# Third layer's attention: order of the evictions and of the value products changed

### What does this kernel compute?

```python
q = x @ Wq + bq
k = x @ Wk + bk
v = x @ Wv + bv
q, k, v = (to_heads(q), to_heads(k), to_heads(v))
scores = jnp.einsum('bdsh,bdth->bdst', q, k) / SCALE   # SCALE = 2
weights = jax.nn.softmax(scores, axis=-1)
feats = jnp.einsum('bdst,bdth->bdsh', weights, v)
feats = feats.transpose(0, 2, 1, 3).reshape(B, S, F)
return feats @ Wo + bo
```

### What was edited?

On ScalarE the two exponentials of a step follow each other. Of the four transposed evictions of a step three stay on ScalarE (both heads' first halves ahead of the exponentials, the second head's second half behind them), and the first head's second half goes to VectorE, between its two normalisations. The eviction of the attention tile, with its bias, moves to VectorE too, behind the maxima. On TensorE the value products are shifted by half a step: iteration n makes the second half of step n - 2 and the first half of step n - 1.

```diff
--- before.py
+++ after.py
@@ -2044,11 +2044,10 @@
                 if n - 1 < STEPS:
                     turn(n - 1, 0)
                 if n >= 2:
-                    values(n - 2, 0)
+                    values(n - 2, 1)
                 if n - 1 < STEPS:
                     turn(n - 1, 1)
-                if n >= 2:
-                    values(n - 2, 1)
+                    values(n - 1, 0)
                 if n >= 5 and n % 2 == 1:
                     out((n - 5) // 2)
                 if n == STEPS + 1:
@@ -2067,21 +2066,12 @@
                 act.activation(probs[:, b, :], S[b], ACT.Exp, bias=nmax[:, b:b + 1],
                                accum_out=rsum[:, b:b + 1]).then_inc(exped, 1)
 
-            def keep_turned(n, c):
-                for b, sem in ((0, even_kept), (1, odd_kept)):
-                    act.wait_ge(turned, 4 * n + 2 * c + b + 1)
-                    if c == 0 and n >= 2:
-                        act.wait_ge(valued, n - 1)
-                    act.activation(probs_t[:, n % 2, b, 4 * c:4 * c + 4, :], T[b].rearrange("p (t d) -> p t d", t=4),
-                                   ACT.Copy).then_inc(sem, 1)
-
-            def keep_att(i):
-                act.wait_ge(valued, PAIRS * (i + 1))
-                if i >= 2:
-                    act.wait_ge(outed, i - 1)
-                for k in range(KT):
-                    last = act.activation(att[:, i % 2, k, :], V[:, k, :], ACT.Identity, bias=bias[:, 2, k:k + 1])
-                last.then_inc(att_kept, 1)
+            def keep_turned(n, c, b):
+                act.wait_ge(turned, 4 * n + 2 * c + b + 1)
+                if c == 0 and n >= 2:
+                    act.wait_ge(valued, n - 1)
+                act.activation(probs_t[:, n % 2, b, 4 * c:4 * c + 4, :], T[b].rearrange("p (t d) -> p t d", t=4),
+                               ACT.Copy).then_inc((even_kept, odd_kept)[b], 1)
 
             act.wait_ge(core.early_in, 48)
             for n, (what, m, c) in enumerate(GROUPS):
@@ -2100,15 +2090,13 @@
                                    ACT.Copy).then_inc(kv_kept, 1)
             for n in range(1, STEPS + 2):
                 if n - 1 < STEPS:
-                    keep_turned(n - 1, 0)
+                    keep_turned(n - 1, 0, 0)
+                    keep_turned(n - 1, 0, 1)
                 if n < STEPS:
                     exps(n, 0)
+                    exps(n, 1)
                 if n - 1 < STEPS:
-                    keep_turned(n - 1, 1)
-                if n < STEPS:
-                    exps(n, 1)
-                if n >= 3 and n % 2 == 1:
-                    keep_att((n - 3) // 2)
+                    keep_turned(n - 1, 1, 1)
             for i in range(TILES):
                 norm.keep(act, i, T)
 
@@ -2142,6 +2130,19 @@
                     dve.wait_ge(turned, 4 * (n - 1) + 3 + b)
                 dve.tensor_scalar(probs_n[:, b, :], probs[:, b, :], rinv[:, b:b + 1], None,
                                   ALU.mult).then_inc(normed, 1)
+
+            def keep_turned(n):
+                dve.wait_ge(turned, 4 * n + 3)
+                dve.tensor_copy(probs_t[:, n % 2, 0, 4:8, :],
+                                T[0].rearrange("p (t d) -> p t d", t=4)).then_inc(even_kept, 1)
+
+            def keep_att(i):
+                dve.wait_ge(valued, PAIRS * (i + 1))
+                if i >= 2:
+                    dve.wait_ge(outed, i - 1)
+                for k in range(KT):
+                    last = dve.tensor_scalar(att[:, i % 2, k, :], V[:, k, :], bias[:, 2, k:k + 1], None, ALU.add)
+                last.then_inc(att_kept, 1)
 
             def add(i):
                 dve.wait_ge(outed, i + 1)
@@ -2173,7 +2174,12 @@
                     maxes(n, 0)
                 if n < STEPS:
                     maxes(n, 1)
+                if n >= 3 and n % 2 == 1:
+                    keep_att((n - 3) // 2)
+                if n < STEPS:
                     invert(n, 0)
+                if n - 1 < STEPS:
+                    keep_turned(n - 1)
                 if n >= 6 and n % 2 == 0:
                     add((n - 6) // 2)
                 if n < STEPS:
```

### Where does the old version spend its time?

One profiled execution on the slowest core, in us unless ns is written; L12 is line 12 of the kernel. 1 busy time (PEld: TensorE's weight loads), 2 busy tenths in 40 slices (PEclk: granted clock), 3 DMA queues, 4 the chain that ended last, 5 costly groups with the idle time before them and its releaser, 6 DMA issues. The chain is left out here.

```text
span 1716.5 us, 23749 instructions
## 1 busy us (share of the span) xinstructions
PE 1462.5 (85%) x8010; PEld 1124.0 (65%) x8010; DVE 1014.4 (59%) x2194; ACT 549.4 (32%) x1252; POOL 221.3 (13%) x341
## 2 busy tenths in 40 slices
PE   6999999999999828508999999998989899898126
PEld 4788887888878617404777777776876466686014
DVE  3676666666672531164878868777244367443795
ACT  3333333333320102104344444443022366422401
POOL 1000000000000061362111111112000000000120
PEclk9999999999999775758999999999989999899657
DMA  4000000000000314502000000000110200001000
GB/s 176 12 19 9 9 18 9 18 9 18 0 20 1 144 35 153 189 14 71 22 7 14 14 1 22 1 1 24 69 56 1 83 1 1 13 1 25 0 0 25
DMA packets 17196, 56.11 MB, mean 33 GB/s; under 512 B 3947, under 2 KB 7867, under 8 KB 15969
## 3 DMA queue, kind: packets, MB, share of 16 engines
q1 hardware_dynamic: 10976, 47.96, 8.2%
q0 software_dynamic: 3840, 5.14, 0.9%
q10 hardware_dynamic: 2304, 2.10, 0.4%
HBM read 51.10 MB, written 9.44 MB: 35 GB/s over the span
## 5 line engine op out<-in xcount | busy, mean ns | idle before, releaser
L555 ACT ACTIVATE arena<-acc,nmax 128x128 f32<-128x128 f32 (+7 forms) x128 | 94.9, 742 | 280.0 <-DVE nmax L632 260.0
L477 PE MATMUL acc<-arena,v 128*128 128x128 f32 x1152 | 149.3, 275 | 0.0
L632 DVE TENSOR_REDUCE nmax<-acc 128x1 f32<-128x128 f32 (+7 forms) x128 | 96.8, 756 | 85.8 <-PE acc L456 84.2
L477 PEld LDWEIGHTS acc<-arena,v 128*128 128x128 f32 x1152 | 143.1, 192 | 5.0 <-issue 0.2
L455 PE MATMUL acc<-kt,arena 128*128 128x512 f32 (+3 forms) x384 | 145.2, 487 | 0.0
L180 ACT ACTIVATE ht<-acc,modc 128x128 f32<-128x128 f32 x128 | 49.8, 454 | 273.3 <-PE acc L170 273.0
L1422 PE MATMUL acc<-v,xn 128*128 128x256 f32 x576 | 134.8, 379 | 0.3 <-ACT o L1527 0.3
L1520 ACT ACTIVATE arena<-acc,nmax 128x256 f32<-128x256 f32 (+7 forms) x128 | 94.4, 740 | 107.8 <-DVE nmax L1639 107.2
L1422 PEld LDWEIGHTS acc<-v,xn 128*128 128x128 f32 x576 | 108.1, 190 | 15.8 <-ACT o L1527 0.5
L1392 PE MATMUL acc<-k,wmod 128*128 128x512 f32 (+3 forms) x288 | 109.0, 499 | 4.3 <-ACT arena L1520 2.4
L1639 DVE TENSOR_REDUCE nmax<-acc 128x1 f32<-128x256 f32 (+7 forms) x128 | 94.9, 754 | 28.1 <-PE acc L1393 21.7
(11 more groups left out here) (334 smaller groups left out, 2856.3 us busy)
## 6 DMA issues: line engine op xcount, KB each, us to landing
wexp<-in_l_wexp SPq DMA_DIRECT2D x16, 768.0 KB, 4.9
wmod<-in_wmod SPq DMA_DIRECT2D x4, 1536.0 KB, 7.6
early<-in_l_wqkv SPq DMA_DIRECT2D x14, 385.0 KB, 3.1
wo<-in_l_wo SPq DMA_DIRECT2D x2, 2048.0 KB, 8.2
arena<-in_arena SPq DMA_DIRECT2D x1, 3072.0 KB, 12.2
arena<-in_arena SPq DMA_DIRECT2D x1, 2310.0 KB, 8.5
slots_in<-zero SPq DMA_DIRECT2D x4, 512.0 KB, 13.1
rows<-slots_in ACTq DMA_DIRECT2D x16, 128.0 KB, 2.1
```

The costliest lines, as they stand in the source:

```text
L477: last = pe.matmul(V[:, (i % 4) * P:(i % 4) * P + P], v[b][:, j, :], probs_t[:, s % 2, j, :], start=(j == 0), stop=(j == causal_blocks(i) ...
L555: act.activation(probs[:, s % 2, 0:n], S[s % 2][:, 0:n], ACT.Exp, bias=nmax[:, s % 2:s % 2 + 1], accum_out=rsum[:, s % 2:s % 2 + 1]).then_ ...
L632: dve.tensor_reduce(nmax[:, s % 2:s % 2 + 1], S[s % 2][:, 0:n], AX_X, ALU.max, negate=True).then_inc(maxed, 1)
```

### How long did it take before?

| what | value |
|---|---|
| measured time, median (range) | 1723.95 us (1722.47 to 1725.98) |
| profiled execution's own time | 1718.12 us |
| its span | 1716.5 us |
| busy in the span: TensorE, VectorE, ScalarE | 1462.5, 1014.4, 549.4 us |
| window 1365 to 1480 us: TensorE, VectorE, ScalarE busy | 103.59, 75.75, 73.83 us |
| granted clock in that window | 1.00 |
| VectorE: one maximum L2133, scaling L2143, reciprocal L2139 | 1219, 753, 164 ns |
| VectorE: each half of the addition L2148, L2150 | 417, 424 ns |
| VectorE: statistics L145, L147, L149; norm's scaling L161 | 422, 182, 154; 408 ns |
| ScalarE: one transposed eviction L2075, one exponential L2067 | 602, 1130 ns |
| ScalarE: one half of the attention eviction L2083 | 404 ns |

### What was expected?

TensorE was taken to bind steps 1 to 4 and VectorE to decide from step 5; savings of 3.5, 1.6 and 1.0 us summed to 6.1, so 1718. Predicted: 1718.2 us, range 1715.5 to 1722.0.

### Did it help?

Faster: a run takes 0.55% less time than it did.

| | before | after |
|---|---|---|
| median time (range) | 1723.46 us (1720.22 to 1725.98) | 1713.94 us (1710.42 to 1716.42) |
| ratio, 95% interval | | 0.9945 [0.9927, 0.9963] |
| span of the profiled execution | 1716.5 us | 1712.8 us |
| ahead of the stage, to the first scores of the loop | 1364.17 | 1365.81 |
| the stage, from there to the next norm's last transposes (start to start) | 119.65 | 113.02 |

The account below looks back on a forecast made before the run.

Parts of the forecast that it names:

- The sum within the stage: Savings over the fifteen-step stage: 3.5 in steps 1 to 4, 1.6 in late pairs, 1.0 in the drain, 6.1 us.
- The first four steps: Steps 1 to 4, without output product or next layer's statistics: each loses about 0.87 us, 3.5 in all.
- The late steps: From step 5 on VectorE decides; a pair takes 13.65 us against 13.99, and five pairs save about 1.6.
- The drain: Behind the last step: one value product (1.03) has been done earlier, saving 1 us.
- The moved copy: Eviction moved to VectorE, after the first reciprocal and scaling of an even step: 0.55 us, as another layer's like copy.
- the work ahead of the odd step's maxima: VectorE's work from an even step's first exponential (4.8) through the statistics, ending at 8.8 us; the maxima start 0.7 late.
- the last one, from the stage to the time: The stage's 6.1 us saving was carried over to the whole time, giving 1718.
- The rival on the slower side: Steps 6 to 15 each 0.9 us longer: 9 us against 4.5 saved, time 1728.5; chance of slower 0.05.

### Why was the prediction wrong?

The forecast was 1718.2 us, 1715.5 to 1722.0; measured were 1713.94. The direction was right and the mechanism within the stage (the attention loop and its drain, the work left to TensorE behind the last step) held; the size of the whole and the lower end of the range were wrong.

**The main cause of the gain is that ScalarE's two exponentials follow each other, so that the second starts 0.96 us earlier and the scores' only buffers are free as soon as TensorE wants them.** With this order alone, nothing moved to VectorE and nothing shifted, the kernel took 1713.9 us, ratio 0.9946 [0.9933, 0.9960], the same as the whole change with 0.9945 and 0.9946. Its stage took 111.9 us instead of 119.65, and TensorE's wait for exponentials in the loop fell from 9.1 to 1.5 us (to 0.4 with the whole change).

**The sum within the stage (6.1 forecast, 6.63 measured).** The first four steps were put at 3.5 us: from the first scores of the loop to those of step 5 it took 27.67 us before and 23.98 after, 3.7 less. The late steps were to be decided by VectorE, in pairs of 13.65 us against 13.99: they took 13.69, and the value product waited 0.53 us for the attention eviction behind the late maxima, as forecast; steps 5 to 15 gave 1.5 us (forecast 1.6). The drain was put at 1.0 and gave 1.4, since a wait of 0.33 us for a normalisation went with the product.

**Two slips in VectorE's part of an odd step's start made up for each other.** The moved copy was put at 0.55 us, from a mean over four shapes; copies of its own shape took 0.68 us before the change too, and so did the moved one. And the work ahead of the odd step's maxima was said to end 8.8 us into a pair, where its terms (4.8, 0.95, 0.55, 0.9, 0.95, 0.8) add up to 8.95. Measured were 8.68, as an instruction of VectorE can start before the recorded end of the one ahead of it: the addition began 0.60 us after the copy that lasted 0.68. That the pair came out at 13.69 is in part luck.

**The step that failed is the last one, from the stage to the time:** the 6 us were taken off one median, and the range left 2.7 us to the lower side, as if everything outside the stage, and the granted clock within it, stood still. The time fell by 9.5 and 9.9 us in two comparisons, 2.9 and 3.2 us more than the stage. Of the 4.3 us between forecast and measurement these are 2.9; 0.5 is the stage's own, 0.5 a median of the kernel before that came out at 1723.46 instead of 1723.95, and 0.35 the forecast's distance from its own sum (1723.95 less 6.1 is 1717.85).

The rest moves by itself. The unchanged code ahead of the stage took 1364.2, 1371.3 and 1362.9 us in three executions of the kernel before. The three had spans of 1716.5, 1723.9 and 1715.2 us, 1718.5 on the average, while its median time of 1723.5 less the 1.6 us between time and span is 1721.9: its traces are quicker executions than its usual ones, by about 3 us. So the spans of the first two traces differ by 3.7 us only, where the medians differ by 9.5; the stage took 119.65 us in all three, and its 6.63 are not touched by this.

**What the remaining 3 us are is not settled.** They are at the edge of what the times can tell: the intervals of the two comparisons reach down to 6.4 and 7.1 us, and the stage alone gives 6.6 and 6.7. Nor is it an amount that every changed kernel gains: the exponentials' order alone gave 1.6 us beyond its stage and the change with the value products unshifted 1.8, while the two kernels that got slower (told below) lost 13.3 and 22.4 us with stages 13.8 and 22.3 us longer, so nothing was left over. Each of these times has an interval of 2 to 3 us to either side. The code behind the stage took 1.3 us more, not less (233.9 to 234.2 against 232.7 to 232.9), in all seven traces of kernels that differed, one with four small memsets on VectorE included. One thing that can add to the 3 us was seen: in step 1 TensorE waits 2.44 us in the old order. In three traces the clock held at 1.00 behind it; in the kernel with the memsets (ratio 0.9994) it fell to 0.66 over 5 us and the step behind took 8.5 us instead of 6.9. The change shortens this wait to 0.44 us. How often the clock falls there in unprofiled executions is not known. That a differing program shifts the whole by 3 to 4 us was tried with the memsets and not found.

**The rival on the slower side** (VectorE's order delays maxima and the shifted product in every late step, 1728.5 us) is real in kind and was small in size: 0.6 us in each odd step of five pairs, since the attention eviction on VectorE ended 11.5 us into a pair. Put back on ScalarE with the rest of the change kept, it made the product wait 2.25 us and the kernel take 1736.0 us, and the shift without the other edits took 1746.3 us. So the moved attention eviction is what makes the shift bearable, and neither is needed: with the products unshifted and the rest of the change kept the kernel took 1715.6 us and the stage 113.3, with the exponentials' order alone 111.9.

### What carries over to other kernels?

Where one buffer is released by the last of several operations of an in-order engine, put those operations next to each other and let evictions that are needed only a step later wait behind them; a few lines can be the whole gain, so price each part of a combined change alone. Ahead of a shift of the consumer, look whom it will wait for at its new place. And take the range of a time from several executions: a stage may repeat to 0.1 us in three traces while the rest of the program moves by 8. A price is taken from rows of one shape: a group's mean over several shapes put the moved copy at 0.55 us instead of 0.68.

### What did the runs show of the hardware?

Waits of TensorE of 2.25 to 2.44 us, in a stage where it was busy otherwise, were followed by a lower granted clock in some cases and not in others: four of seven waits of 2.37 us in the kernel with the shift alone, all five of 2.25 us with the attention eviction back on ScalarE, and one of four of 2.44 us in the old order. Behind a wait of 2.37 us in the kernel with the shift alone, the 7.2 us from 1473.8 had a mean of 0.56, near the lower of the two levels (1.2 GHz), and the output product took 2.08 us instead of 1.13:

```profile
1473.80:1481.00 7.20, 7.19 (x30) 4.12 (x31) 0.83 (x3) 0.00 (x0) 0.00 (x0) 0.56 0.00 0
```

Waits of 0.5 to 0.8 us in the loop left the clock at 1.00, as did one of 1.47 us and two of 1.89. The Trainium skill, "TensorE: Matmul & The Clock Gate", section "Part 1: The HAM clock gate (the "warmup" mystery)", says that the gate follows how busy the array has recently been and that its window runs freely, so that one kernel's slow part differs from run to run; the traces agree, since the same wait of 2.44 us was followed by scores of 1.99 us in one execution and of 3.10 in another. The slow stretch cost 1.6 us behind that wait. With the shift alone an odd step took 9.51 us where the clock held behind its wait, and 10.94, 11.08 and 11.34 us where it fell, the last with 1.2 us more in the next step. So a wait of 2.4 us with a fall behind it cost 3.8 to 5.4 us in all.
